# First attention of a four-layer stack: value products issued two units at a time, with eleven exponential buffers

### What is the reference?

```python
q = tanh(x @ Wq.T / tau); k = tanh(x @ Wk.T / tau); v = sigmoid(x @ Wv.T / tau)
qw, kw = windows_of_4(q), windows_of_4(k)      # 32 features each
vs = v shifted by one token; kw, vs repeated 4 times over the heads
scores = einsum('bhqd,bhkd->bhqk', qw, kw) * scale + bias   # bias -inf unless key < query
e = exp(scores - max); p = e / sum(e)
out = einsum('bhqk,bhkd->bhqd', p, vs)
out = out * v_emb1 + (1.0 - out) * v_emb0
return out @ Wo.T
```

### What does the change do?

The value products run only at every second unit, for two units in a row: those of units m - 4 and m - 3. The ring of exponential tiles has eleven tiles in place of ten. The list of the order is the same.

```diff
@@ -915,7 +915,7 @@
-S_RING, S_LEAD, E_RING, LAG = 3, 2, 10, 3
+S_RING, S_LEAD, E_RING, LAG = 3, 2, 11, 3
 WARM = 3
@@ -1220,7 +1220,8 @@
                     while m < len(B_UNITS) and ahead < min(len(B_JOBS), B_LAST_JOB[m] + S_LEAD + 1):
                         scores(ahead)
                         ahead += 1
-                    if m >= LAG:
+                    if m >= LAG and (m - LAG) % 2 == 1:
+                        values(m - LAG - 1)
                         values(m - LAG)
                 elif what == "in_turn":
                     pe.wait_ge(xn_ok, m + 1)
```

### Where does the old version spend its time?

One profiled execution on the slowest core, in us unless ns is written; L12 is line 12 of the kernel. 1 busy time (PEld: TensorE's weight loads), 2 busy tenths in 40 slices (PEclk: granted clock), 3 DMA queues, 4 the chain that ended last, 5 costly groups with the idle time before them and its releaser, 6 DMA issues. The chain is left out here.

```text
span 876.9 us, 11872 instructions; the slowest of 8 cores (870.1 to 877.5 us)
## 1 busy us (share of the span) xinstructions
PE 708.1 (81%) x4227; PEld 258.3 (29%) x4227; DVE 565.2 (64%) x1168; ACT 524.9 (60%) x577; POOL 93.4 (11%) x146
## 2 busy tenths in 40 slices
PE   3589899999999999992287777674639778999897
PEld 1222133323332332321132222121315213444335
DVE  4355558676867685776855999999575274761123
ACT  0387889888988899880226998787014203446110
POOL 1600001010101010111110000000025420000001
PEclk9789999999999999995579798998659858999989
DMA  5422411111101110000600000000002990000000
GB/s 125 99 61 96 124 46 59 42 60 39 61 28 60 40 60 29 1 2 0 207 1 2 1 0 1 0 1 1 4 0 80 193 152 3 1 3 2 1 0 24
DMA packets 42744, 37.49 MB, mean 43 GB/s; under 512 B 14920, under 2 KB 40904, under 8 KB 42276
## 3 DMA queue, kind: packets, MB, share of 16 engines
q1 hardware_dynamic: 40548, 35.32, 15.5%
q0 software_dynamic: 768, 0.79, 0.4%
q10 hardware_dynamic: 1360, 0.53, 0.4%
HBM read 19.13 MB, written 4.51 MB: 27 GB/s over the span
## 5 line engine op out<-in xcount | busy, mean ns | idle before, releaser
L1290 ACT ACTIVATE b_E<-b_psS,itau 128x1024 f32<-128x1024 f32 (+1 forms) x320 | 304.4, 1039 | 35.7 <-PE b_psS L1191 27.8
L1191 PE MATMUL b_psS<-b_Q,b_K 98*128 98x512 f16 (+3 forms) x768 | 169.3, 335 | 15.0 <-issue 7.0
L1213 PE MATMUL b_psO<-b_E,b_vx 128*9 128x512 f32 (+3 forms) x1536 | 161.4, 495 | 0.4
L1191 PEld LDWEIGHTS b_psS<-b_Q,b_K 98*128 98x128 f16 x768 | 58.2, 99 | 165.6 <-ACT b_E L1290 81.5
L1350 DVE TENSOR_TENSOR b_E<-b_E,visible 128x256 f32<-128x256 f32 (+1 forms) x160 | 78.7, 525 | 33.6 <-ACT b_E L1290 33.3
L1853 PE MATMUL p_psZ<-Bp,ident_bf 128*128 128x512 bf16 x192 | 61.8, 437 | 39.8 <-DVE p_u L1944 35.8
L2548 ACT ACTIVATE ao_E<-ao_psS 128x1024 f32<-128x1024 f32 (+2 forms) x48 | 42.3, 882 | 76.7 <-PE ao_psS L2484 76.7
L2562 DVE TENSOR_REDUCE ao_mx<-ao_psM 128x1 f32<-128x512 f32 (+1 forms) x80 | 54.4, 691 | 33.9 <-PE ao_psM L2499 19.6
L1964 DVE TENSOR_TENSOR_SCAN p_st<-p_st,p_sq 128x1024 f32<-128x1024 f32 x32 | 73.0, 2282 | 1.2 <-ACT p_sq L1905 1.2
L163 POOL TENSOR_SCALAR b_rstd<-b_stats 128x4 f32<-128x4 f32 (+1 forms) x26 | 12.2, 470 | 352.0 <-DVE b_stats L156 352.0
L1867 PE MATMUL p_psY<-p_st,p_ones 128*32 128x512 f32 x128 | 36.1, 691 | 12.8 <-DVE p_st L1971 12.8
(11 more groups left out here) (269 smaller groups left out, 948.4 us busy)
## 6 DMA issues: line engine op xcount, KB each, us to landing
b_Q<-b_qp SPq DMA_DIRECT2D x364, 32.0 KB
x<-in_x SPq DMA_DIRECT2D x3, 1024.0 KB, 7.6
b_K<-k SPq DMA_DIRECT2D x21, 128.0 KB
k<-p_k_parts SPq DMA_DIRECT2D x4, 384.0 KB, 3.0
x<-k SPq DMA_DIRECT2D x3, 384.0 KB
v<-p_vx SPq DMA_DIRECT2D x2, 544.0 KB, 3.5
ao_V<-v SPq DMA_DIRECT2D x4, 272.0 KB, 13.9
x<-in_x SPq DMA_DIRECT2D x2, 512.0 KB, 5.3
```

What stands on the lines that cost most here:

```text
L1191: last = pe.matmul(out[:, h, :], K[0:ROWS, b % 2, g, kt * P:(kt + 1) * P], Q[0:ROWS, qc, g * HG + h0 + h, q0:CH], start=True, stop=not diag)
L1213: last = pe.matmul(psO[s % 2][row:row + M, q0:CH], v, e[:, h, :], start=kt == 0, stop=kt == (qc + 1) * TPC - 1)
L1290: act.activation(view(E[t % E_RING], B_JOBS[t]), view(slot(("scores", t)), B_JOBS[t]), ACT.Exp, scale=c.itau[:, 2:3]).then_inc(e_ready, 1)
```

### What were the times without the change?

| what | value |
|---|---|
| measured, median of 3 | 896.18 us (895.04 to 924.78) |
| the profiled execution's own time | 880.07 us |
| its span on the slowest core | 877.5 us (870.1 to 877.5 over the cores) |
| TensorE matmuls busy | 708.1 us (81%) |
| VectorE busy | 565.2 us (64%) |
| ScalarE busy | 524.9 us (60%) |
| score matmuls in the first attention, x768 | 169.3 us |
| value matmuls in the first attention, x1536 | 161.4 us |

### What was expected?

ScalarE and TensorE nearly in balance in the first attention bound the return at about 28 us; 10 to 15 us gained against 8 to 15 given back nearly cancel, 3 us less than 896: 893 us, 80% range 879 to 909.

### Faster or slower?

Change in run time: +0.6%.

The changed kernel is slower: the ratio to the kernel before is 1.006, with a 95% interval of 1.0043 to 1.0077, which is about 5 us of 880.

A forecast was written before the change was run, and what follows sets the result against it.

The forecast's parts named there:

- a quicker supply of scores: First attention: ScalarE idles 35.7 us before exponentials, 27.8 ended by score matmuls; about 28 us is the most returnable.
- Pairing saves about 19 us of TensorE time: First attention, TensorE: two switches of about 0.1 us removed for every two of 192 units, 0.2 us x 96.
- It helps where TensorE lags: First attention: gain of 10 to 15 us on narrow units and behind other matmuls, nothing on wide units.
- heavy groups: Projections, transposes and a query-key-value group behind pairs: each wait grows by up to 0.8 to 0.98 us, 8 to 15 in all.
- the sum: First attention: gain of 10 to 15 us and loss of 8 to 15 expected nearly to cancel, leaving 3 us less.
- the pairs themselves starving ScalarE by 0.2 us on narrow units: First attention, narrow units: pairs starve ScalarE by 0.2 us, counted only in the slower case of about 915 us.
- the way to the other side: First attention: switches matter little, bursts cost a full value group, narrow units starve; about 915 us. Slower by over 2%: 0.13.
- its two ranges: First attention: 10 to 15 us gained where TensorE lags, 8 to 15 us given back at some 17 places.
- The eleventh buffer for exponentials: First attention: it spares ScalarE from most waits on the later value products; no size given.

### Why was the prediction wrong?

The forecast was 3 us faster, within 2%. The kernel became slower, by a ratio of 1.006 (1.0043 to 1.0077), about 5 us. The change is within 2% and the median of 886.45 us lies in the range of 879 to 909, but the direction is the other one. That the median lies in the range supports nothing in the working: by the two medians alone (894.6 us before) the kernel would even be faster, and it is the ratio that tells.

**The main cause.** For each block of work, a unit of 128 keys by up to 512 queries, TensorE writes scores, ScalarE takes their exponentials, and TensorE multiplies these by the values. Two groups of value products in a row keep TensorE from writing scores for 1.62 or 1.84 us in place of 0.77 or 0.98. The 0.71 us until the next exponential can start come on top. Ahead of the units of 256 queries ScalarE's stock of written scores doesn't last that long (2.10 us against 1.84 + 0.71), and the waits before those 32 exponentials rose from -0.3 to 14.1 us in sum, 0.45 us each on the mean. With the pairs kept apart only at the 31 places where the next scores are those of a 256-query unit, these waits were -0.3 us again and the kernel took 1.0011 (0.9990 to 1.0032) of the time before. With no pair, but with TensorE kept as long from the scores at these places by matmuls of zeros, those waits were 23.9 us and the ratio 1.0227 (1.0181 to 1.0274), part of which is the 27 us of work that the zeros add.

**ScalarE and TensorE are nearly in balance, so a quicker supply of scores can return 28 us at most.** The balance was read rightly and is closer than the prediction had it. It took two exponentials of a 512-query unit as 2.08 us, twice the group's mean of 1.039 us; but that is a mean over three widths, and records that follow each other overlap. In the kernel before, four of the widest in a row took

```profile
123.77 4.14 ACT L1290 ACTIVATE b_E<-b_psS,itau 128x1024 f32<-128x1024 f32 x4
```

which is 1.00 us from one start to the next and 2.00 us a unit, against 1.95 us for TensorE. The bound of 28 us was not tested, as nothing was returned: ScalarE's idle time before exponentials went up, from 36.2 to 43.6 us on core 6.

**Pairing saves about 19 us of TensorE time, 0.2 us a pair.** Too large, but of the right order: from the start of the first exponential to the end of the last the matmuls kept TensorE busy for 339.9 us before and 326.5 after (mean over the cores), 13.5 us less, or 0.14 us for each of 96 pairs. One pair of 512-query groups takes 1.84 us to the next scores in place of twice 0.98, which is 0.12 us less. The Trainium skill, "TensorEngine Tiling (Array Packing)", section "Key Properties", says that a change of the tiling mode drains TensorE; the trace agrees in that the boundary costs time, 0.12 us at this one. TensorE's idle time in the same stretch rose from 13.8 to 33.2 us, so all of what was saved, and more, turned into waiting.

**It helps where TensorE lags, on narrow units and behind the other matmuls, by 10 to 15 us.** The size was met, the places only in part, and that is partly luck. The waits spared are 14.2 us and stand at the second unit of each step, where a step is the run of four or eight units of the same queries and heads. 8.6 of them are in the eight-unit steps, whose second unit is 512 queries wide, where the prediction expected nothing; 5.6 are in the four-unit steps, where it is 384 wide. At the narrow units of 256 queries the pairs cost time and saved none.

**About 17 heavy groups (transposes, projections, query-key-value groups) behind a pair give back 8 to 15 us.** Too large. Kept apart at these 17 places alone, the kernel still took 1.0045 (1.0025 to 1.0064), and the stage lost 2.1 of its 6.1 extra us. One of the 17 stands behind the last exponential; at the 13 others that aren't ahead of a 256-query unit the waits right behind grew by 3.5 us in sum. At one projection the wait grew from 0.63 to 0.87 us, not by a whole value group, since the pair's first group had been left out one unit earlier and TensorE came to the place ahead.

**The step that failed** is the sum: it set the gain against the heavy groups only, and left the narrow units out. The prediction did see them, as "the pairs themselves starving ScalarE by 0.2 us on narrow units", but only as part of the way to the other side; measured they cost 0.45 us on the mean at each of 32 places, 14.4 us, the largest term of all. In place of 10 to 15 us gained against 8 to 15 lost at heavy groups it was 14.2 gained, 14.4 lost at the narrow units and 7.1 lost at all other exponentials, of which 3.5 behind heavy groups: 7.3 us more of waits, a stage 6.1 us longer. The 3 us of the forecast don't follow from its two ranges either, whose middles are 1 us apart. The Trainium skill, "Perfetto Trace Analysis", section "Optimization Strategy", reads a gap that repeats regularly on the engine that should be saturated as a possible lack of SBUF or PSUM for the next tile. The trace agrees in that the gap repeats: 0.12 to 0.45 us at 26 of the 32 narrow units on core 6, and the stock is bounded by three PSUM tiles. That a fourth tile would close it was not tried.

**The eleventh buffer for exponentials spares ScalarE from most waits on the later value products.** Right. With pairs and ten buffers the kernel took 1.0117 (1.0071 to 1.0163) and 15.5 us of ScalarE's waits ended with value products; with eleven it was 0.6 us. Eleven buffers without pairs gave 1.0003 (0.9977 to 1.0029).

**Still open.** With pairs kept apart both at the narrow units and at the heavy groups, the kernel took 1.0021 (0.9990 to 1.0051). The pairs that remain bring no gain that the runs can show; whether they cost the last 2 us can't be told.

### What carries over to other kernels?

When two engines feed each other over a short ring, count the stock ahead of the slower one in microseconds, for the shortest jobs of the loop and not the mean one. Compare it with the longest stretch in which the feeder does something else, plus the time that it then needs for the next job: here 2.10 us against 1.84 + 0.71. Grouping work to save switches makes that stretch longer; time saved on an engine that then waits is worth nothing. A busy time that falls beside an idle time that grows on both engines was the mark of it here.

### What did the runs show of the hardware?

Four rounds of 9-column bf16 matmuls over 512 columns, each round on the four groups of 32 partitions of one PSUM tile, took 0.87 us (140.01 to 140.88), 0.22 us a round of four, at a granted clock of 1.00. Four score matmuls of 512 columns, each of which writes all 128 partitions, took 0.97 us in the kernel before at the same granted clock, 0.24 us each. So the four matmuls of a round ran side by side. The value group in f32, 8 matmuls of 512 columns, took 0.98 us to the next scores, boundary included, and in a pair 0.92 us (1.84 for two).
